# Image 0 written as im2col in four parts instead of two, and the experts' raw weights loaded later

## Chip, core and metric

The kernel runs on one core of a Trainium2 chip. The metric is the device time of one execution in microseconds; the time before is the median of three runs.

## The reference, cut to what matters

Four images of 64 channels and 56x56 pixels (fp32) go through four stages, one after the other:

```
x = L0(x)   # 3x3 conv, weights by sign only; the 576-long sum is cut into 36 groups of 16,
            # each divided by 16, clipped to [-16, 15] and rounded before they are added up,
            # then the total wraps to 8 bits and is scaled
x = L1(x)   # self-attention over 3136 pixels (query and key of width 8), plus x
x = L2(x)   # depthwise 3x3, batch norm, relu, cut; pointwise 64x64, batch norm, relu, cut
x = L3(x)   # router picks 2 of 8 experts; each: 3x3 conv 64->128, silu, 1x1 conv; plus shared 1x1 and x
```

The change is in the preparation of L0 for image 0, and in when L3's expert weights are prepared. In L0 each group of 16 terms is rounded by itself, so the products are not accumulated across the 576 terms; they come out as 18 steps of two groups for each quarter of the image, and each step is rounded on ScalarE and clipped on VectorE.

## The kernel before

**Layout.** An image stands on 128 partitions as two halves of 28 rows by 64 channels. Each half is cut into NSUB = 4 chunks of ROWS = 7 rows; SUB = 7 x 58 = 406 elements is one chunk with its padding columns. For L0 an fp32 pixel is split into PARTS = 3 bf16 numbers (a cast, the remainder, a cast, the remainder, a cast; `parts`), so that the products are exact.

**im2col through DRAM.** SyncE (SP) writes `parts`, shifted by each of the KK = 9 taps, into a DRAM scratch (`im2col<-parts`, L535 for image 0 and L546 for the others), and reads it back with 32 rows of the 576 by 3 parts on 96 partitions (`front<-im2col`, L560). One tile load is GROUP = 3 steps and three DMAs; a chunk has GROUPS = 6 loads, an image LOADS = 24 loads and STEPS = 72 steps. Loads rotate through SLOTS = 5 slots: load l waits until the steps of load l - 5 are done.

**The order of the start.** For image 0, `load_first(s)` brings the rows of x that `first_rows(s)` names, VectorE splits them (`first_split_rows`, L1259 and L1265, five operations), `first_im2col(s)` writes nine DMAs. There are two parts: s = 0 is chunks 0 and 1 (rows 0 to 16), s = 1 is chunks 2 and 3 (rows 17 to 29). SP runs a queue in program order (L611 to L620): x loads, the nine writes of part 0, loads 0 to 4, then loads 5 to 11 with the nine writes of part 1 strewn between them (two ahead of load 5, then one behind each load), the x of image 1, loads 12 to 23. Load 0 waits for all nine writes of part 0, load 12 for all nine of part 1. VectorE does the split of part 0 first, then turns the signs of L0's weights into `w0_lhs` (L1291 to L1306), then the split of part 1, and only then goes into the round of blocks.

**The round of blocks.** `image_round(-1)` runs on TensorE, ScalarE and VectorE in 72 blocks in the same order on each. Step j of image 0 is in block j x 58 // 72. A step is four matmuls (`main_step`, L945), a rounding on ScalarE (`round_step`, L749), a clip on VectorE (L1394), and four or five blocks later a sum on TensorE (`sum_step`, L959). PSUM holds two steps at a time (`ring_free`), the rounded values RING = 7. Behind the eighteenth step of a chunk come its result (L1401 to L1405), queries and keys (L973, L756, L1443) and values (L989). The small work of preparing all other weights is in the same blocks (`setup(m)`): blocks 0 to 7 have rows turned by TensorE and copied out by VectorE (`out_of`), where a job on TensorE waits for the copy of the job before the last (`prep_out`, two banks). In block 6 ScalarE issues the load of the experts' raw weights, 2304 KB (L851, `w1_raw`), and from block W1_AT = 26 on, in every second block, TensorE turns those of one of the E = 8 experts (L920, L923) and VectorE copies them into `table` (L1369, L1370). The table is read first when image 0's experts are chosen.

**After it.** Attention of image 0 begins when queries and keys of the image are there. While its 25 tiles run, GpSimd splits image 1 (`split`), for which it waits for x of image 1 and for all writes of image 0.

Of the kernel before, what the change touches and what calls it, by code (L numbers as in the profile page):

```python
# [28 lines left out]
ROWS = 7  # L29
CH = ROWS * W  # L30
NCH = H // ROWS
NSUB = NCH // 2
PITCH = W + 2
FLAT = H * PITCH
PADDED = (H + 2) * PITCH
HIN = HROWS + 2
# [5 lines left out]
KK = 9  # L42
# [10 lines left out]
LOADS = NSUB * GROUPS  # L53
SLOTS = 5
SUB = ROWS * PITCH
# [72 lines left out]

def first_rows(s):

    return (0, 2 * ROWS + 3) if s == 0 else (2 * ROWS + 3, HIN)


def step_block(b, j):
# [76 lines left out]
def build(nc, t_in, out):  # L211
    scratch = [nc.dram_tensor(f"im2col{i}", [2, KDIM, PARTS, HFLAT], BF16, kind="Internal").ap() for i in range(2)]
    im_by_tap = [s.rearrange("h (c k) p n -> k (h c) p n", k=KK) for s in scratch]
# [4 lines left out]
    with ExitStack() as ctx:  # L218
# [3 lines left out]
        def sem(name):  # L222
            return ctx.enter_context(nc.semaphore(name))
# [47 lines left out]
        parts = sb("parts", [P, PARTS, HPADDED + 2], BF16)  # L271
# [71 lines left out]
        prep_mm, prep_out, root_done = sem("prep_mm"), sem("prep_out"), sem("root_done")  # L343

        edges_zeroed, pads_zeroed = sem("edges_zeroed"), sem("pads_zeroed")
        x_first, im_first = [sem(f"x_first{s}") for s in range(2)], [sem(f"im_first{s}") for s in range(2)]
        first_split, first_parts = sem("first_split"), sem("first_parts")
        x_in, split_step, im_written = sem("x_in"), sem("split_step"), sem("im_written")
        tile_in = [sem(f"tile_in{s}") for s in range(SLOTS)]
# [153 lines left out]
            u, ex = divmod(k, TOPK)  # L503
            return ex, UNIT_AT[u], UNIT_PAIRS[u]

        W1_AT = 26
        prep_jobs = 3 + 1 + 1 + 2 + 3 + 1 + 2 * E

        def prep_bank(n):
# [5 lines left out]
        def _(sp):  # L515
            def load_first(s):

                lo, hi = first_rows(s)
                for h in range(2):
                    r0, r1 = (max(lo, 1), hi) if h == 0 else (lo, min(hi, HIN - 1))  # L520
                    y = r0 - 1 if h == 0 else r0 + HROWS - 1
                    sp.dma_start(xf[C * h:C * h + C, r0:r1, :].rearrange("c y x -> c (y x)"),
                                 x_flat[0:C, y * W:(y + r1 - r0) * W]).then_inc(x_first[s], 16)
# [6 lines left out]
            def first_im2col(s, lo=0, hi=KK):  # L530

                sp.wait_ge(first_parts, s + 1)
                for k in range(lo, hi):
                    at = (k // 3) * PITCH + k % 3 + 2 * SUB * s
                    sp.dma_start(im_by_tap[0][k][:, :, 2 * SUB * s:2 * SUB * s + 2 * SUB], parts[:, :, at:at + 2 * SUB])\  # L535
                      .then_inc(im_first[s], 16)

            def im2col(n):
# [10 lines left out]
            def load_tiles(n, lo, hi):  # L549

                for l in range(lo, hi):
                    at, (s, g) = n * LOADS + l, divmod(l, GROUPS)
                    if n == 0 and l in (0, LOADS // 2):
                        sp.wait_ge(im_first[s // 2], 16 * KK)
                    if n > 0 and l == 0:
                        sp.wait_ge(im_written, n * 32 * KK)
                    if at >= SLOTS:
                        sp.wait_ge(main_mm, GROUP * (at - SLOTS + 1))
                    for k in range(GROUP):
                        sp.dma_start(tiles[:, at % SLOTS, k], im_by_pair[n % 2][:, g * GROUP + k, :, SUB * s:SUB * s + SUB])\  # L560
                          .then_inc(tile_in[at % SLOTS], 16)
# [46 lines left out]
                    sp.dma_start(out_flat[e * C:e * C + C, HALF * h + at:HALF * h + at + n],  # L608
                                 shared[C * h:C * h + C].rearrange("p s n -> p (s n)")[:, at:at + n]).then_inc(out_done, 16)

            load_first(0)  # L611
            load_first(1)
            first_im2col(0)
            load_tiles(0, 0, 5)
            first_im2col(1, 0, 2)
            for l in range(5, 12):
                load_tiles(0, l, l + 1)
                first_im2col(1, l - 3, l - 2)
            load_x(1)
            load_tiles(0, 12, LOADS)  # L620
            for b in range(B):
                if b > 0:
                    copy_x3(b - 1)
# [32 lines left out]
        def _(pool):  # L656
# [45 lines left out]
            def split(n, k):  # L702

                at, i = divmod(k, 2 * PARTS - 1)
                part, take = divmod(i, 2)
                rows = slice(SPLIT_ROWS[at], SPLIT_ROWS[at + 1])
                if k == 0:
                    pool.wait_ge(x_in, n * 32)
                    if n == 1:
                        for s in range(2):  # L710
                            pool.wait_ge(im_first[s], 16 * KK)
                    else:
                        pool.wait_ge(im_written, (n - 1) * 32 * KK)
                if i > 0:
                    pool.wait_ge(split_step, SPLITS * (n - 1) + k)
                if take:
                    pool.tensor_tensor(xf[:, rows], xf[:, rows], part_px[part][:, rows], ALU.subtract).then_inc(split_step, 1)
                else:
                    pool.tensor_copy(part_px[part][:, rows], xf[:, rows]).then_inc(split_step, 1)
# [17 lines left out]
        def _(act):  # L737
# [90 lines left out]
            def image_round(b):  # L828
                ahead, e = b < B - 1, b - 1
                if b >= 0 and ahead:  # L830
                    round_step(b, 0)
                    round_step(b, 1)
                if e >= 0:
                    shared_silu(b, e, 0)
                    shared_silu(b, e, 1)
                for m in range(BLOCKS):
                    for j in MAINS[b][m] if ahead else ():
                        round_step(b, j)
                    if e >= 0 and m % BPP == HALF_DONE[0] + 1:
                        silu(e, m // BPP * 2)  # L840
                    if e >= 0 and m % BPP == 0 and m > 0:
                        silu(e, m // BPP * 2 - 1)
                    if b >= 0:
                        if m in (PLANS[b].relu, PLANS[b].relu + 1):
                            y_relu(b, m - PLANS[b].relu)
                        if m in PLANS[b].pw:
                            z_relu(b, PLANS[b].pw.index(m))
                        if m == PLANS[b].logit + 1:
                            router_exp(b)
                    elif m == 6:  # L850
                        act.dma_start(w1_raw, t_in["L3_conv_w1"].rearrange("e h c a b -> h e c (a b)")).then_inc(w1_in, 16)  # L851
                    elif m == 10:
                        act.wait_ge(var_ready, 1)
                        act.activation(bn_r[:], bn_v[:], ACT.Sqrt).then_inc(root_done, 1)
                    for i in QK_AT[b][m - 1] if ahead and m > 0 else ():
                        if i < LAST_K:
                            second_part(b, i)
                    for i in QK_AT[b][m] if ahead else ():
                        first_part(b, i)
                    if ahead and LAST_K in QK_AT[b][m]:  # L860
                        second_part(b, LAST_K)
                        second_part(b, LAST_Q)
                if e >= 0:
                    silu(e, NCONV - 1)
# [7 lines left out]
            for m in range(UNIT_BLOCKS):  # L872
                k, n = divmod(m, BPU)
# [10 lines left out]
        def _(pe):  # L884
# [12 lines left out]
            def setup(m):  # L897
# [13 lines left out]
                if m == 6:  # L911
                    pe.wait_ge(w2_ready, 1)
                    job(*[lambda ps, e=e: pe.transpose(ps[:, C * e:C * e + C], w2_raw[:, e, :], ident[0:C, 0:C])
                          for e in range(E)])
                if m >= W1_AT and m % 2 == 0 and m < W1_AT + 2 * E:
                    e = (m - W1_AT) // 2
                    if e == 0:
# [326 lines left out]
        def _(dve):  # L1244
# [9 lines left out]
            def first_split_rows(s):  # L1254

                lo, hi = first_rows(s)
                dve.wait_ge(x_first[s], 32)
                for i in range(PARTS):
                    last = dve.tensor_copy(part_px[i][:, lo:hi], xf[:, lo:hi])  # L1259
                    if i == PARTS - 1:  # L1260
                        last.then_inc(first_parts, 1)
                        break
                    last.then_inc(first_split, 1)
                    dve.wait_ge(first_split, 4 * s + 2 * i + 1)
                    dve.tensor_tensor(xf[:, lo:hi], xf[:, lo:hi], part_px[i][:, lo:hi], ALU.subtract).then_inc(first_split, 1)  # L1265
                    dve.wait_ge(first_split, 4 * s + 2 * i + 2)

            n = [0]
# [32 lines left out]
            for g0 in range(0, NPAIR, 8):  # L1301
                k = min(8, NPAIR - g0)
# [10 lines left out]

            def setup(m):

                if m == 0:
                    dve.wait_ge(params_in, 16 * NLOADS)
                    dve.tensor_copy(rows_in[0:NARROW, C:P], rows_in[0:NARROW, 0:C]).then_inc(rows_ready, 1)
                    for a in range(3):
                        for p in range(3):  # L1320
                            dve.tensor_copy(rep8[:, a, p, :], ident[0:D, 0:D])
# [37 lines left out]
                if m == 7:  # L1359
# [6 lines left out]
                    link(dve.tensor_tensor(qk_bias_m[:], qk_bias[:], part_mask[:, :, 0], ALU.mult))  # L1366
                if m >= W1_AT and m % 2 == 0 and m < W1_AT + 2 * E:
                    e = (m - W1_AT) // 2
# [13 lines left out]
                if m in (20, 22):  # L1382
                    i = (m - 20) // 2
                    g, mean, be, bi = ((G1, ME1, BE1, DW_B), (G2, ME2, BE2, PW_B))[i]
# [330 lines left out]
            for m in range(UNIT_BLOCKS):  # L1715
                k, n = divmod(m, BPU)
# [28 lines left out]
```

## Time and profile before

| | |
|---|---|
| median of 3 runs | 1073.43 us (1071.67 to 1075.85) |
| the profiled execution | 1071.84 us |
| its span | 1070.0 us |
| mean granted TensorE clock | 0.969 |
| busy: PE, DVE, ACT, POOL | 87%, 76%, 77%, 15% of the span |
| first step of image 0 begins | 33.12 us |
| last step of image 0 begins | 122.35 us |

Busy shares are means over stages with different limits. In the slices of the page each digit is a fortieth of the span, 26.75 us, so the change lies in the first five of them. "DMA share" is the mean busy share of the core's 16 DMA engines; it can come out a little over 1 where packets overlap. A line such as `SPq L535` is SP's queue issuing a DMA, not the transfer itself.

### The profile page before, as it was taken

What the parts mean: (1) busy time and instruction counts of PE and PEld (TensorE: products, weight loads), DVE (VectorE), ACT (ScalarE), POOL (GpSimd) and SP (SyncE); (2) the same over time, 40 slices, a digit from 0 to 9 for tenths busy, and PEclk for the clock granted to TensorE, in tenths of its full rate; (3) what the DMA queues carried; (4) which work ended last, traced back from release to release, by engine and by line L of the source; (5) the groups of instructions that cost most, each with busy time, mean ns of one, the idle gap of its engine ahead of it and who ended that gap; (6) DMA issues with size and microseconds to landing.
All of it is one profiled execution on the core that took longest, in us unless ns stands there. A gap on an engine that the chain in (4) does not pass through costs nothing.

```text
span 1070.0 us, 20415 instructions
## 1 busy us (share of the span) xinstructions
PE 932.5 (87%) x7064; PEld 387.3 (36%) x7064; DVE 810.1 (76%) x2049; ACT 819.8 (77%) x1979; POOL 157.9 (15%) x296
## 2 busy tenths in 40 slices
PE   0669689998776899999889899989889899999997
PEld 0336333334332233344444333345344233334322
DVE  7457699996867999968555899968655799967544
ACT  0477799997876999987775899977776799972333
POOL 0000045221000352210000352210000122210200
PEclk9999989998898899999999899999999899999999
DMA  7996006903535069023430668113430600000600
GB/s 237 289 321 154 15 1 237 304 2 80 150 103 129 1 225 306 12 56 88 131 79 9 133 211 270 31 44 99 113 96 9 133 2 1 2 2 8 146 18 22
DMA packets 98918, 114.16 MB, mean 107 GB/s; under 512 B 8750, under 2 KB 94526, under 8 KB 98814
## 3 DMA queue, kind: packets, MB, share of 16 engines
q1 hardware_dynamic: 96352, 109.95, 36.7%
q10 hardware_dynamic: 2462, 2.89, 0.9%
q8 instruction: 56, 0.92, 0.4%
q14 instruction: 48, 0.39, 0.1%
HBM read 51.12 MB, written 48.11 MB: 93 GB/s over the span
## 4 chain that ended last, share of the span: by engine, by line
ACT 37%; PE 35%; issue 14%; DVE 9%; DMA 3%; SPq 1%; POOL 0%; DVEq 0%; ACTq 0%; POOLq 0%
ACT probs L772 26%; PE acc L1114 9%; PE work L945 6%; ACT rounded L749 4%; PE acc L1014 3%; PE acc L959 3%; DVE probs L1443 3%; ACT probs L756 3%; PE work L973 2%; PE work L1003 2%; PE acc L1108 2%; ACT factor L777 2%; PE acc L1130 2%; DMA front<-im2col 1%; DVE dw_y L1488 1%
## 5 line engine op out<-in xcount | busy, mean ns | idle before, releaser
L772 ACT ACTIVATE probs<-work,neg_max 128x448 f32<-128x448 f32 (+1 forms) x700 | 434.6, 648 | 10.7 <-DVE neg_max L1410 10.7
L1410 DVE TENSOR_REDUCE neg_max<-work 128x1 f32<-128x448 f32 (+1 forms) x700 | 393.3, 616 | 5.6 <-PE work L1003 5.6
L1014 PE MATMUL acc<-probs,rounded 128*64 128x448 f32 (+3 forms) x1600 | 334.2, 499 | 2.3 <-POOL rounded L700 2.2
L749 ACT ACTIVATE rounded<-work 128x784 int16<-128x784 f32 x288 | 225.9, 819 | 80.9 <-PE work L945 75.4
L1003 PE MATMUL work<-k,q 96*64 96x448 bf16 x1372 | 247.1, 379 | 23.1 <-ACT probs L772 10.7
L700 POOL TENSOR_TENSOR rounded<-v_bias,v_factor 128x256 f32<-128x256 f32 (+1 forms) x200 | 108.1, 562 | 799.4 <-DVE v_factor L1427 799.4
L945 PE MATMUL work<-front,w_lhs 96*64 96x392 bf16 x1152 | 152.9, 353 | 59.9 <-DVE probs L1443 23.5
L1394 DVE TENSOR_SCALAR rounded<-rounded 128x784 bf16<-128x784 int16 x288 | 101.9, 360 | 114.9 <-ACT rounded L749 113.6
L1003 PEld LDWEIGHTS work<-k,q 96*64 96x64 bf16 x1372 | 78.1, 108 | 284.0 <-ACT probs L772 272.5
L772 ACT ACTIVATION_READ_ACCUMULATOR probs<-work,neg_max 128x1 f32 (+1 forms) x700 | 153.9, 220 | 0.0
L1114 PE MATMUL acc<-x_hv,chosen 128*64 128x392 f32 x768 | 151.6, 494 | 0.7 <-DVE x_pad L1475 0.6
L1014 PEld LDWEIGHTS acc<-probs,rounded 128*64 128x64 f32 (+1 forms) x1600 | 117.0, 139 | 32.6 <-issue 7.9
L945 PEld LDWEIGHTS work<-front,w_lhs 96*64 96x64 bf16 x1152 | 60.7, 114 | 132.8 <-issue 40.0
L959 PE MATMUL acc<-rounded,sel 128*64 128x392 bf16 x576 | 90.3, 350 | 6.5 <-DVE probs L1401 3.3
L1114 PEld LDWEIGHTS acc<-x_hv,chosen 128*64 128x64 f32 x768 | 55.0, 136 | 39.9 <-issue 31.4
L809 ACT ACTIVATE probs<-acc,chosen 128x392 f32<-128x392 f32 x48 | 32.4, 674 | 45.7 <-PE acc L1114 45.6
L1488 DVE SCALAR_TENSOR_TENSOR dw_y<-x_pad,dw_w,dw_y 128x784 f32<-128x784 f32 x64 | 64.6, 1028 | 0.0
L1443 DVE SCALAR_TENSOR_TENSOR probs<-work,qk_bias,probs 96x784 f32<-96x784 f32 x30 | 30.7, 1029 | 33.6 <-ACT probs L756 33.4
L959 PEld LDWEIGHTS acc<-rounded,sel 128*64 128x64 bf16 x576 | 34.8, 115 | 52.3 <-issue 25.6
L756 ACT ACTIVATE probs<-work,qk_bias_m,part_mask 96x784 bf16<-96x784 f32 x30 | 29.8, 999 | 23.1 <-PE work L973 23.0
L764 ACT ACTIVATE probs<-probs,part_mask 96x784 bf16<-96x784 f32 x32 | 30.3, 946 | 7.9 <-DVE probs L1443 7.9
L973 PE MATMUL work<-x_pad,wqk 64*64 64x392 f32 x240 | 27.5, 534 | 7.5 <-ACT rounded L749 3.6
(220 smaller groups left out, 662.2 us busy)
## 6 DMA issues: line engine op xcount, KB each, us to landing
im2col<-parts SPq DMA_DIRECT2D x72, 609.0 KB, 7.6
front<-im2col SPq DMA_DIRECT2D x288, 152.2 KB, 2.9
x_hv<-x SPq DMA_DIRECT2D x24, 406.0 KB, 8.4
xf<-in_x SPq DMA_DIRECT2D x6, 406.0 KB, 9.9
out<-shared SPq DMA_DIRECT2D x24, 98.0 KB, 2.2
x_hv<-in_L_conv_w ACTq DMA_DIRECT2D x1, 2304.0 KB, 15.4
front<-x_pad SPq DMA_DIRECT2D x8, 203.0 KB, 4.1
front<-dw_y SPq DMA_DIRECT2D x8, 203.0 KB, 6.1
```

The source lines that it names most:

```text
L700: pool.tensor_tensor(v_scaled[0:rows, odd, lo:hi], vt, f, ALU.mult).then_inc(v_ready, 1)
L749: act.activation(rounded[:, m % RING], ring_banks(b, "main", m), ACT.Copy).then_inc(round_done, 1)
L772: act.activation(probs[0:rows, odd, u], work[0:rows, energy_bank(t % TURN, u), 0:KEYS], ACT.Exp, bias=neg_max[0:rows, odd, u:u + 1], accum ...
L945: mm = pe.matmul(out[C * half:C * half + C, h], w0_lhs[:, g, half, :], img[:, h, :, 0:W], start=True, stop=True)
L959: mm = pe.matmul(acc[C * h:C * h + C, l0_bank(b, s), 0:CH], sel[:], clipped[:, j % RING, h], start=(g == 0), stop=(g == NPAIR - 1))
L1003: mm = pe.matmul(work[r:r + C, energy_bank(t % TURN, u), 0:KEYS], queries[:, t * P + r:t * P + r + C], rhs, start=True, stop=True)
L1014: mm = pe.matmul(acc[C * h:C * h + C, s, 0:n], v_scaled[0:rows, odd, u, :], probs[0:rows, odd, u, at:at + n], start=(t == 0), stop=(t == N ...
L1114: mm = pe.matmul(acc[C * part:C * part + C, CONV_BANK + half, 0:CH], chosen[:, e % 2, ex, to:to + C], taps(src, slice(0, P), at, c + NSUB ...
L1394: dve.tensor_scalar(clipped[:, m % RING], rounded[:, m % RING], QMIN, QMAX, ALU.max, ALU.min)\
L1410: dve.tensor_reduce(neg_max[0:rows, t % 2, u:u + 1], work[0:rows, energy_bank(t % TURN, u), 0:KEYS], AX.X, ALU.max, negate=True).then_inc( ...
L1443: dve.scalar_tensor_tensor(out=rest[:, i % 2], in0=ring_banks(b, "qk", i)[0:QROWS], scalar=qk_bias[:, w:w + 1], in1=h1[:, i % 2], op0=ALU. ...
L1488: dve.scalar_tensor_tensor(out=dw_y[:, r0:r0 + n], in0=src, scalar=w, in1=dw_y[:, r0:r0 + n], op0=ALU.mult, op1=ALU.add).then_inc(tap_done, 1)
```

## The change

Image 0 goes through `load_first`, the split and `first_im2col` in four parts, one per chunk, instead of two. The parts are rows 0 to 9, 10 to 16, 17 to 23 and 24 to 29. A write DMA is 406 elements wide instead of 812, and there are 36 instead of 18. SP's order is new, and VectorE does the splits of parts 2 and 3 in blocks 4 and 13 of the round. The load of the experts' raw weights moves from block 6 to block 14, their turning from block 26 on to block 34 on.

```
 def first_rows(s):
-    return (0, 2 * ROWS + 3) if s == 0 else (2 * ROWS + 3, HIN)
+    return (ROWS * s + 3 if s else 0, ROWS * s + ROWS + 3 if s < NSUB - 1 else HIN)
...
-        W1_AT = 26
+        W1_AT = 34
...
             def first_im2col(s, lo=0, hi=KK):
...
-                    at = (k // 3) * PITCH + k % 3 + 2 * SUB * s
-                    sp.dma_start(im_by_tap[0][k][:, :, 2 * SUB * s:2 * SUB * s + 2 * SUB], parts[:, :, at:at + 2 * SUB])\
+                    at = (k // 3) * PITCH + k % 3 + SUB * s
+                    sp.dma_start(im_by_tap[0][k][:, :, SUB * s:SUB * s + SUB], parts[:, :, at:at + SUB])\
...
             def load_tiles(n, lo, hi):
...
-                    if n == 0 and l in (0, LOADS // 2):
-                        sp.wait_ge(im_first[s // 2], 16 * KK)
+                    if n == 0 and g == 0:
+                        sp.wait_ge(im_first[s], 16 * KK)
...
-            load_first(0)
-            load_first(1)
+            for s in range(NSUB):
+                load_first(s)
             first_im2col(0)
             load_tiles(0, 0, 5)
-            first_im2col(1, 0, 2)
-            for l in range(5, 12):
-                load_tiles(0, l, l + 1)
-                first_im2col(1, l - 3, l - 2)
+            first_im2col(1)
+            for s in (2, 3):
+                for l in range(6 * s - 7, 6 * s - 2):
+                    load_tiles(0, l, l + 1)
+                    first_im2col(s, 2 * l - 12 * s + 14, min(2 * l - 12 * s + 16, KK))
+                load_tiles(0, 6 * s - 2, 6 * s - 1)
             load_x(1)
-            load_tiles(0, 12, LOADS)
+            load_tiles(0, 17, LOADS)
...
-                    elif m == 6:
+                    elif m == 14:
                         act.dma_start(w1_raw, t_in["L3_conv_w1"].rearrange("e h c a b -> h e c (a b)")).then_inc(w1_in, 16)
...
             def setup(m):
+                if m in (4, 13):
+                    first_split_rows(2 if m == 4 else 3)
                 if m == 0:
```

Semaphores and GpSimd's wait for the writes of image 0 go over four parts instead of two.

## Rows read from the trace of the kernel before

**Rows 1.** Page: the span in 40 slices, DMA share in tenths.
```profile
DMA  7996006903535069023430668113430600000600
```
**Rows 2.** Timeline, first 36 us: start, us, engine, line, operation, output<-input, count.
```profile
0.80 2.49 SPq L522 DMA_DIRECT2D xf<-in_x  x4
...
6.03 1.15 DVE L1259 CAST parts<-xf 128x952 bf16<-128x952 f32 x1 [4.10 <-DMA xf<-in_x]
...
11.94 10.71 SPq L535 DMA_DIRECT2D im2col<-parts  x9
...
21.31 0.90 DVE L1259 CAST parts<-xf 128x728 bf16<-128x728 f32 x1
...
29.42 7.24 SPq L560 DMA_DIRECT2D front<-im2col  x15
```
**Rows 3.** Chain of waits in the first 130 us: start, us, what.
```profile
1.44 4.47 DMA xf<-in_x
...
21.33 8.07 DMA im2col<-parts
...
30.28 2.79 DMA front<-im2col
...
51.07 11.36 DMA front<-im2col
```
**Rows 4.** Waits of the first 132 us: us in total, times, longest.
```profile
PE work L945 <- DMA front<-im2col: 13.1, 2, 11.9
...
SPq L560 <- DMA im2col<-parts: 12.8, 2, 6.7
```
**Rows 5.** Stretches of 6 us; last two columns DMA share and GB/s.
```profile
54.00:60.00 6.00, 4.30 (x40) 1.78 (x40) 2.53 (x7) 5.99 (x10) 0.00 (x0) 1.00 1.06 372
...
78.00:84.00 6.00, 5.59 (x76) 4.73 (x74) 3.94 (x9) 3.81 (x5) 0.00 (x0) 0.94 1.14 250
```
**Rows 6.** DMA view of 165 to 193 us (only image 1's writes): GB/s in 40 slices.
```profile
GB/s 369 367 360 383 362 367 360 367 357 362 369 355 371 360 362 362 367 364 357 123 39 21 0 0 0 0 23 0 0 304 362 367 357 369 362 362 364 364 360 367
```
**Rows 7.** Page: DMA issues, KB of one, median us from issue to landing.
```profile
im2col<-parts SPq DMA_DIRECT2D x72, 609.0 KB, 7.6
front<-im2col SPq DMA_DIRECT2D x288, 152.2 KB, 2.9
...
x_hv<-in_L_conv_w ACTq DMA_DIRECT2D x1, 2304.0 KB, 15.4
```
**Rows 8.** Timeline of PE, steps of image 0 (four matmuls each), and one key product.
```profile
33.12 1.52 PE L945 MATMUL work<-front,w_lhs 96*64 96x392 bf16 x8 [11.92 <-DMA front<-im2col]
...
56.80 0.52 PE L945 MATMUL work<-front,w_lhs 96*64 96x392 bf16 x4
...
65.73 0.50 PE L945 MATMUL work<-front,w_lhs 96*64 96x392 bf16 x4
...
71.07 0.86 PE L945 MATMUL work<-front,w_lhs 96*64 96x392 bf16 x8 [0.73 <-DVE v_bias L1458]
...
81.17 0.85 PE L945 MATMUL work<-front,w_lhs 96*64 96x392 bf16 x8
...
101.04 0.86 PE L945 MATMUL work<-front,w_lhs 96*64 96x392 bf16 x8
...
110.17 0.89 PE L973 MATMUL work<-x_pad,wqk 64*64 64x392 f32 x8 [0.28 <-ACT rounded L749]
...
113.24 0.52 PE L945 MATMUL work<-front,w_lhs 96*64 96x392 bf16 x4 [1.39 <-DVE probs L1443]
...
116.07 0.86 PE L945 MATMUL work<-front,w_lhs 96*64 96x392 bf16 x8 [0.28 <-DVE v_bias L1458]
```
**Rows 9.** Timeline around block 4 and 5 of the round.
```profile
42.49 0.14 DVE L1344 COPY qk_bias<-acc 96x2 f32<-96x2 f32 x1
...
42.83 0.37 PE L908 MATMUL acc<-ident,x_pad 64*128 64x64 f32 x1
```
**Rows 10.** Timeline of ACT: the load of the raw weights, and a stretch without a gap.
```profile
46.11 0.45 ACTq L851 DMA_DIRECT2D x_hv<-in_L_conv_w  x1
...
54.41 7.46 ACT L749 ACTIVATE rounded<-work 128x784 int16<-128x784 f32 x10
```

More of the change, by code:

```diff
@@ L345, in build @@
         edges_zeroed, pads_zeroed = sem("edges_zeroed"), sem("pads_zeroed")
-        x_first, im_first = [sem(f"x_first{s}") for s in range(2)], [sem(f"im_first{s}") for s in range(2)]
+        x_first, im_first = [sem(f"x_first{s}") for s in range(NSUB)], [sem(f"im_first{s}") for s in range(NSUB)]
         first_split, first_parts = sem("first_split"), sem("first_parts")
@@ L709, in split @@
                     if n == 1:
-                        for s in range(2):
+                        for s in range(NSUB):
                             pool.wait_ge(im_first[s], 16 * KK)
```

## The prediction, made before the changed kernel was run

> **What bounds the kernel now.** The change touches only the start, so I read the page's slices first, then the chain of waits and the timeline of the first 130 us, and last the DMA view. The slices show the DMA engines 70% to 90% busy in the first three slices and 60% in the fourth [rows 1]; nowhere else are they so full for so long. The chain shows what stands ahead of the first step: the load of x lands at 5.91 us, five operations of VectorE split it, nine writes are issued from 11.94 on and the last lands at 29.40, the first tile load is there at 33.07 [rows 2, 3]. TensorE sits idle 11.9 us for it [rows 4]. After that it waits for a tile load once more, for 1.2 us (13.1 less 11.9) [rows 4]: load 8, which lands at 62.43 after 11.36 us in the queue [rows 3]. Else the round goes by the engines: ScalarE makes ten roundings in 7.46 us where nothing disturbs it [rows 10]. So the start has two limits close together, the round's own work and the DMA queue. Everything behind the round follows it in a row, so what the round gains or loses is gained or lost at the end.
>
> **Prices.** A write of 609.0 KB (623.6 kB) [rows 7] at the 364 GB/s that writes alone reach [rows 6] takes the 16 engines 1.71 us. A tile DMA of 152.2 KB (155.9 kB) [rows 7] at 250 GB/s [rows 5] takes 0.62 us. The raw weights (2304 KB, 2.36 MB) [rows 7] at the 372 GB/s of a mixed stretch [rows 5] take 6.3 us; they landed 15.4 us after issue [rows 7], so they hold 6.3 / 15.4 = 41% of the engines while they run. Test on load 8: ahead of its end stand 27 tile DMAs (16.7 us), five writes (8.6) and the raw weights (6.3), 31.6 us; measured from 29.42 [rows 2] to 62.43 it is 33.0. So I add 1.4 us for start and landing.
>
> The unknown is the write of half the width. It has as many pieces as before (128 partitions x 3 parts = 384), of 812 B instead of 1624. If time goes by bytes it is 0.86 us. A tile DMA has 192 pieces of 812 B, so by its price 384 cost 1.24 us; if a piece costs the same whatever its length it stays 1.71. The whole-width write is the nearest row in direction and in both ends, the tile DMA only in length. I take 0.98, a third of the way from 0.86 to 1.24, and keep 0.86 and 1.71 as ends. Four halves then cost 35.3 us of DMA time instead of 30.8: the change adds DMA work in the one place where the queue is full.
>
> The Trainium skill (DMA: Bandwidth & Descriptors, How a descriptor splits into AXI transactions) says that a piece not starting on a 256 B boundary also pays for the bytes below its start. By that a half piece would take some 54% of a whole one, an estimate of 0.92 us per write, and the sum below would gain 1.6 us more or so. The tile DMAs, whose pieces start as unevenly, cost 0.62 us against the 0.46 that the rule would make, so for reads the trace doesn't bear it out. For writes no run yet shows it; its result lies inside the forecast's own range below.
>
> **The change, part by part.** (1) x of part 0 is 10 rows instead of 17. Its bounds are no gain and 1.8 us (7/17 of the 4.47 that the load takes in the chain [rows 3]); I take the middle, 0.9. Eight issues instead of four hold SP till about 5.8 (0.62 each [rows 2]), which the split covers. (2) The split runs over 560 elements instead of 952. 952 take 1.15 us and 728 take 0.90 [rows 2], so 560 take 0.74: five save 2.1. The first write is issued at 8.9. (3) Nine writes took 29.42 - 11.94 = 17.5 us: 15.4 of transfer and 2.1 of landing. Now 9 x 0.98 + 2.1 = 10.9, so load 0 goes out at 19.9, 9.5 us earlier, and the first step at 23.6. The weights' signs take VectorE 9.3 us from 8.9 on and part 1's split 3 us: done at 21.3, still ahead.
>
> (4) VectorE's split of part 2 (7 rows, 392 elements, 0.56 us by the same line, five make 2.9 with gaps) was once hidden ahead of the first step and now stands in block 4. Behind it are the copies at 42.49, and TensorE's job at 42.83 waits for the first of them [rows 9]; TensorE runs in order, so all steps behind wait too. I take 2.7 us lost (bounds 0 and 2.9). The split of part 3 in block 13 (2.6 us) delays clips; a sum comes some five steps (3.7 us at 0.75) behind its step and its clip ends about 1.9 behind, so 1.8 are covered: 0.6 lost (0 to 2.6). (5) By the engines alone the round is then 9.5 - 2.7 - 0.6 + 1.2 (the stall for load 8, if it goes) = 7.4 us earlier.
>
> (6) The queue. Ahead of load 9's end stand 30 tile DMAs (18.6 us), the 9 writes of chunk 1 and 8 of chunk 2 (16.7) and the 1.4: 19.9 + 36.7 = 56.6 without the raw weights. Those go out after step 18. It began 23.7 us behind the first one (56.80 less 33.12 [rows 8]; the L945 rows between hold 18 steps), so now at 23.6 + 23.7 + 2.7 = 50.0, its rounding done near 51, instead of 46.11 [rows 10]. Taking 41% from 51 on they push load 9 to 60.5. Step 27 stood at 65.73 [rows 8]: 5.2 us earlier. Load 10 the same way: 59.4 becomes 65.2 against 71.07 [rows 8], 5.9. Later loads have more room: load 14 comes at 79.0 where its step 42 was at 86.8, and the rest is free of writes. So load 9 ends last, and 5.2 of the 7.4 us are left.
>
> (7) Turning the raw weights moves eight blocks back, eight jobs as before. Their price on the path: 15 steps from 81.17 take 19.9 us with six jobs and two key or query products, 15 from 101.04 take 15.0 with none and one [rows 8]; a product costs about 2.3 (113.24 less 110.17, less a step), so a job costs (4.9 - 2.3) / 6 = 0.4. Four more fall behind step 42, 1.6 us, within load 14's room. They arrive near 66 and are wanted near 80. (8) x of image 1 is issued behind load 16 instead of load 11; GpSimd wants it only in attention, beyond 130 us. The new waits of loads 6 and 18 have the writes landed: load 6's nine are in near 39.5, and queued behind it are chunk 2's writes, already priced.
>
> Sum: 1071.84 - 5.2 = 1066.6 for the profiled execution. The median of the runs is 1.6 above that execution, so I forecast 1073.43 - 5.2 = 1068.2.
>
> **Rivals.**
> A. *Writes go by bytes (0.86 us).* The first step comes 10.6 us earlier, load 9 some 3 us sooner, and the engines' limit (8.5) and the queue's (8.3) meet: 1065.2. For it: writes run steadily at 364 GB/s, near the highest rate in the trace [rows 6]. Against: tile DMAs of the same length run at 250 [rows 5].
> B. *The queue runs late because short pieces cost more.* One mechanism: 26 half writes stand ahead of load 9's end, so each 0.1 us more per write costs 2.6 us or more. At 1.18 us the gain is nil; at the tile price of 1.24 it is 1.6 us slower, 1075.0; at 1.4, 5.7 slower; at the full 1.71, 14 slower, 1087 (load 10 would come at 85). For it: the 250 GB/s, and that the queue is already full. Against: those are reads from DRAM, and the mix with writes ran at 372.
> C. *The start gains and the setup blocks eat it.* Blocks 0 to 7 are a chain of small jobs between TensorE and VectorE; parameters land late behind the writes, splits 2 and 3 cost their full 5.5 us, and the raw weights hold load 9 their full 6.3: gain about 1 us, 1072.4. For it: VectorE's place in that chain [rows 9]. Against: in the blocks behind them it has gaps.
>
> **How the numbers follow.** Forecast 0.42 (its own range 1066.5 to 1070.5), A 0.28, C 0.20, B 0.10. A measurement of this kernel can tell about 0.5%, 5.4 us, from no change. The forecast stands at that bound: 0.18 of its 0.42 is beyond, with A's 0.28 faster 0.46; B beyond it 0.08; the rest, 0.46, is within. The range goes from A with a little more room, 1064.0, to B at the tile price, 1075.0.
>
> **What would show it.** The first step at 23.6 (19 to 30 at the ends); nine writes of part 0 in 10.9 us; GB/s while they run (near 320 by my price, 364 by bytes, 250 by pieces); SP's landing of loads 8 to 10 and whether TensorE waits for them; a gap of 2.7 us on TensorE behind block 4. I am wrong if TensorE waits for no load behind the first (A), or if the steps near load 10 stand later than 71 us (B).

## The result, and the profile after

The changed kernel takes 1082.91 us (median of 4 runs) against 1073.33 for the kernel before on the same chip: a ratio of 1.0084, 95% interval 1.0054 to 1.0114. It is 9.6 us slower where 5.2 us faster was forecast, and the time lies outside the range.

The page of the changed kernel, with its span, the granted TensorE clock and the DMA share in 40 slices (compare [rows 1]):

```profile
span 1082.8 us, 20450 instructions
...
PEclk9959979999969699999999899999999899999999
DMA  7999106822537068213430666204340500000600
```

The third slice (54 to 81 us) stands at half the clock; the kernel before had 9 there. Next, the timeline of SP's queue: start, us, line, operation, count (compare [rows 2]):

```profile
8.02 7.60 SPq L535 DMA_DIRECT2D im2col<-parts  x9
22.22 7.24 SPq L560 DMA_DIRECT2D front<-im2col  x15
29.50 8.26 SPq L535 DMA_DIRECT2D im2col<-parts  x9
...
48.59 1.31 SPq L560 DMA_DIRECT2D front<-im2col  x3
```

The first write goes out at 8.02 (8.9 forecast), the first tile load at 22.22 (19.9 forecast, 29.42 before). Load 6, which waits for chunk 1's nine writes, goes out only at 48.59; the writes were issued from 29.50 on. The chain of waits names the two transfers that hold the start (start, us, what; compare [rows 3]):

```profile
36.44 12.13 DMA im2col<-parts
...
64.22 9.72 DMA front<-im2col
```

TensorE's and SP's waits in the first 132 us (us in total, times, longest; compare [rows 4]):

```profile
PE work L947 <- DMA front<-im2col: 20.1, 6, 8.4
...
SPq L560 <- DMA im2col<-parts: 14.6, 4, 6.6
```

Behind the first load TensorE waits for a load five times more, 11.7 us in all (20.1 less 8.4), where it was once and 1.2 us. The steps (L947 now, L945 before; compare [rows 8]):

```profile
25.71 1.52 PE L947 MATMUL work<-front,w_lhs 96*64 96x392 bf16 x8 [8.44 <-DMA front<-im2col]
...
38.15 0.37 PE L910 MATMUL acc<-ident,x_pad 64*128 64x64 f32 x1 [2.66 <-DVE qk_bias L1348]
...
51.01 1.52 PE L947 MATMUL work<-front,w_lhs 96*64 96x392 bf16 x8 [3.33 <-DMA front<-im2col]
...
68.46 0.87 PE L947 MATMUL work<-front,w_lhs 96*64 96x392 bf16 x4 [5.31 <-DMA front<-im2col]
...
73.99 0.86 PE L947 MATMUL work<-front,w_lhs 96*64 96x392 bf16 x4 [0.29 <-DMA front<-im2col]
...
104.58 0.86 PE L947 MATMUL work<-front,w_lhs 96*64 96x392 bf16 x8
...
123.33 0.86 PE L947 MATMUL work<-front,w_lhs 96*64 96x392 bf16 x8 [0.36 <-DVE v_bias L1462]
```

Counting four matmuls to a step, the start of each step against the kernel before gives the course of the loss:

| step (load) | before | after | difference | what stands there |
|---|---|---|---|---|
| 0 (0) | 33.12 | 25.71 | -7.4 | the smaller first part |
| 8 (2) | 45.20 | 39.69 | -5.5 | part 2's split in block 4 |
| 15 (5) | 53.13 | 51.01 | -2.1 | wait for load 5, 3.3 us |
| 24 (8) | 62.47 | 68.46 | +6.0 | waits for loads 6, 7, 8 |
| 27 (9) | 65.73 | 73.99 | +8.3 | the low point |
| 51 (17) | 101.04 | 104.58 | +3.5 | no turning in blocks 26 to 33 |
| 66 (22) | 116.07 | 123.33 | +7.3 | four turning jobs more |

So 7.4 us were gained, 1.9 lost in block 4 (the job at 38.15 that waits 2.66 us answers to [rows 9]), 13.8 lost between steps 8 and 27, 4.8 won back and 3.7 lost again. Of the 13.8, waits for loads 5 to 9 are 11.7 (1.1 in the kernel before). SP's im2col of image 1, the first thing on its queue behind the round, is issued at 169.80 instead of 162.33. So 7.5 us are lost in the start of these two executions, whose spans differ by 12.8.

Next, stretches of 6 us (us of each engine's busy time, then clock, DMA share, GB/s; compare [rows 5]). The first line is from the kernel before, the others from the changed one:

```profile
36.00:42.00 6.00, 5.38 (x27) 2.49 (x29) 5.39 (x48) 3.79 (x5) 0.00 (x0) 1.00 1.10 309
...
36.00:42.00 6.00, 3.50 (x21) 2.17 (x23) 4.12 (x15) 1.18 (x2) 0.00 (x0) 1.00 1.22 183
42.00:48.00 6.00, 5.66 (x40) 2.74 (x36) 3.10 (x17) 4.29 (x6) 0.00 (x0) 1.00 1.05 206
...
54.00:60.00 6.00, 3.30 (x20) 1.57 (x22) 3.31 (x9) 3.00 (x4) 0.00 (x0) 0.50 1.13 200
60.00:66.00 6.00, 3.15 (x18) 1.12 (x16) 2.99 (x11) 2.45 (x3) 0.00 (x0) 0.50 1.09 285
66.00:72.00 6.00, 3.18 (x20) 1.56 (x24) 0.73 (x2) 2.15 (x3) 0.00 (x0) 0.50 1.08 369
```

The DMA engines are busy all the time (share over 1) and move only 183 to 206 GB/s in the three stretches between 36 and 60 us that are full of half-width writes, where the same stretches moved 309 to 372 before. A piece is the run of bytes that a DMA writes in one place, here 812 B of a row in DRAM; each takes longer. From 54 to 72 us TensorE waits and runs at the lower clock level (0.50): the four matmuls of a step take 0.86 us there, against 0.52 in [rows 8]. It had the upper level for a moment: TensorE ran out of work at 47.7, waited for load 5 until 51.0, and from 50 us on the column shows about 0.50. (For the first stretches read the matmuls and not the clock column: up to 46 us here, and up to 51 in the kernel before, a step's four take 0.86 to 0.87 us where the column says 1.00.)

### The profile page after: what moved, and what is told of

Read it like the earlier page. It is cut to its first block, busy times and chain, and to the rows that moved or that the text cites. A ratio compares the mean times of both kernels' runs of the same rounds, so it can differ in the third digit from the quotient of the medians.

```text
span 1082.8 us, 20450 instructions
## 1 busy us (share of the span) xinstructions
PE 946.8 (87%) x7064; PEld 391.9 (36%) x7064; DVE 810.4 (75%) x2059; ACT 820.7 (76%) x1979; POOL 157.9 (15%) x296
## 4 chain that ended last, share of the span: by engine, by line
ACT 37%; PE 34%; issue 14%; DVE 8%; DMA 4%; SPq 2%; POOL 0%; DVEq 0%; ACTq 0%; POOLq 0%
ACT probs L774 26%; PE acc L1116 9%; PE work L947 6%; ACT rounded L751 4%; PE acc L1016 3%; DVE probs L1447 3%; PE acc L961 2%; ACT probs L758 2%; PE work L975 2%; DMA im2col<-parts 2%; PE acc L1110 2%; ACT factor L779 2%; PE work L1005 2%; DMA front<-im2col 2%; PE acc L1132 1%
## 5 line engine op out<-in xcount | busy, mean ns | idle before, releaser
L947 PE MATMUL work<-front,w_lhs 96*64 96x392 bf16 x1152 | 158.5, 365 | 61.8 <-DVE probs L1447 22.3
L947 PEld LDWEIGHTS work<-front,w_lhs 96*64 96x64 bf16 x1152 | 62.9, 117 | 137.8 <-issue 39.8
L961 PE MATMUL acc<-rounded,sel 128*64 128x392 bf16 x576 | 93.6, 362 | 6.5 <-DVE probs L1405 3.3
## 6 DMA issues: line engine op xcount, KB each, us to landing
x_hv<-in_L_conv_w ACTq DMA_DIRECT2D x1, 2304.0 KB, 16.3
```

The lines of the kernel that those rows point to most:

```text
L947: mm = pe.matmul(out[C * half:C * half + C, h], w0_lhs[:, g, half, :], img[:, h, :, 0:W], start=True, stop=True)
L961: mm = pe.matmul(acc[C * h:C * h + C, l0_bank(b, s), 0:CH], sel[:], clipped[:, j % RING, h], start=(g == 0), stop=(g == NPAIR - 1))
```

## Experiments

The theory after the result: a half-width piece is dear, and the queue is late by that. What makes it dear was open. Theory 1: a piece that begins and ends inside a row of the DRAM scratch is dear. Theory 2: a write is dear when it is mixed with tile loads. Theory 3: a short piece is dear by its length alone.

**1. All writes in a row.** Splits 2 and 3 moved ahead of the round, and:

```
-            first_im2col(0)
-            load_tiles(0, 0, 5)
-            ...
+            for s in range(NSUB):
+                first_im2col(s)
+            load_tiles(0, 0, 17)
```

> The changed kernel, but the splits of all four parts stand ahead of the round on VectorE, and SP issues all 36 half-width writes in a row before any tile load. It prices a half-width write with no tile load near it, chunk by chunk. Theory 1 (the ends of a piece): chunks 0 and 3, whose pieces have one end at the edge of a DRAM row, go at 330 to 350 GB/s (9 writes in 8 to 9 us), chunks 1 and 2, whose pieces begin and end inside the row, at about 190 (9 writes in 14 to 15 us); all 36 in 45 us. Theory 2 (mixing with tile loads, or something else of that time, makes them slow): all four chunks near 340, 36 writes in 33 us. Theory 3 (length alone): all four near 255, 43 us, with no step between chunks. The total is later than both kernels by 10 to 25 us in any case.

Stretches of this kernel with nothing but writes of chunks 1 and up:

```profile
22.00:24.00 2.00, 0.00 (x0) 0.00 (x0) 1.90 (x5) 0.00 (x0) 0.00 (x0) 1.00 1.07 309
24.00:28.00 4.00, 0.00 (x0) 0.00 (x0) 1.10 (x3) 0.00 (x0) 0.00 (x0) 1.00 1.12 241
28.00:32.00 4.00, 0.00 (x0) 0.00 (x0) 0.00 (x0) 0.00 (x0) 0.00 (x0) 1.00 1.12 233
32.00:36.00 4.00, 0.00 (x0) 0.00 (x0) 0.00 (x0) 0.00 (x0) 0.00 (x0) 1.00 1.12 228
36.00:40.00 4.00, 0.00 (x0) 0.00 (x0) 0.00 (x0) 0.00 (x0) 0.00 (x0) 1.00 1.13 233
```

Only the first 2 us of chunk 1 are fast. From 24 to 48 us it is 226 to 241 GB/s without a step between chunks: a half write (311.8 kB) costs 1.36 us at 230 GB/s with no tile load near it. Theory 1 as I put it, with chunk 3 as fast as chunk 0, fell. Theory 2 isn't needed for this price. Nor does it explain why the changed kernel is slower still: from 34 to 37.8 us no tile load is under way there (load 4 has landed at 33.62, load 5 goes out at 37.80), and the engines move 201 GB/s. Total 1104.65 us in its one run, as the tile loads begin at 49.88.

**2. Pieces that begin on 64 B.** The changed kernel with a scratch of its own for image 0, in which a chunk takes 416 elements (832 B) of a row:

```
+    first = nc.dram_tensor("im2col_first", [2, KDIM, PARTS, NSUB, 416], BF16, kind="Internal").ap()
...
-                    sp.dma_start(im_by_tap[0][k][:, :, SUB * s:SUB * s + SUB], parts[:, :, at:at + SUB])\
+                    sp.dma_start(first_by_tap[k][:, :, s, 0:SUB], parts[:, :, at:at + SUB])\
```

> The changed kernel, but image 0 has a DRAM scratch of its own in which each chunk of a row takes 416 elements (832 B, 13 x 64 B) instead of 406, so that every piece begins on a 64 B boundary; all else the same. Theory 1 (the ends of a piece): the nine writes of chunk 1 and those of chunk 2 go at 300 GB/s or more instead of 190, load 8 comes some 8 us sooner, step 24 stands near 58 to 60 us instead of 68.5, and the total falls by 5 to 9 us, to 1074 to 1078. Theory 2 (mixing or the time) and theory 3 (length): the rate stays as it is, step 24 near 68, total 1080 to 1084.

1071.59 us, ratio to before 0.998 (0.9954 to 1.0005): no slower than before. Each against the kernel before as measured beside it, the changed kernel takes 9.6 us more and this one 1.4 less. Its stretches at the same places:

```profile
36.00:42.00 6.00, 5.58 (x33) 3.25 (x35) 3.33 (x19) 1.66 (x3) 0.00 (x0) 1.00 1.12 300
42.00:48.00 6.00, 4.20 (x34) 1.87 (x32) 2.35 (x11) 5.64 (x8) 0.00 (x0) 1.00 1.04 293
...
54.00:60.00 6.00, 2.58 (x26) 0.80 (x21) 4.51 (x16) 3.52 (x5) 0.00 (x0) 1.00 1.05 345
```

300 and 293 GB/s instead of 183 and 206. Step 24 stands at 53.70 (68.46 in the changed kernel), earlier than I expected. This edit alone takes away the loss, so where the pieces begin is what made the queue late. The edit also lets the tile loads begin on 64 B, but those run alike either way: 260 GB/s in the changed kernel (24 to 28 us) and 254 to 260 in run 5 (52 to 60). Load 9 is still 4.3 us late on TensorE: the raw weights' load is issued at 49.78 and stands in front.

**3 and 4. The two halves of the change by themselves.** Four parts with the weights as before (`W1_AT = 26`, load in block 6), and two parts with the weights late (`W1_AT = 34`, block 14).

> Only the four parts: the load of the raw weights is back in block 6 and their turning begins in block 26 again. If the late turning costs on the path (steps 54 to 64 lost 3.7 us in the changed kernel), the total falls by 2 to 4 us, to 1079 to 1081, and the four parts alone explain 6 us of the loss. If the raw weights' 6.3 us of DMA hurt more where they were (ahead of load 5 to 7), it stays at 1083 or rises.

> Only the weights: the kernel before with their load in block 14 and their turning from block 34 on. If the four parts are the cause of the loss, this is 1072 to 1076 (the stall for load 8 is gone, the late turning costs 1 to 3 us). If the move of the weights is the cause, it is 1079 or more.

Four parts alone: 1079.13 us, ratio 1.0053 (1.0026 to 1.0080). Late weights alone: 1079.14, ratio 1.0046 (1.0027 to 1.0065), more than the 1072 to 1076 that I gave it, and in the branch that I had named for the weights as the cause. So each half costs by itself, and the loss is not the dear piece alone: run 2 makes up for its late turning with a round that is 7.8 us ahead at step 51 (93.24 against 101.04) and 3.7 at step 69. In the traces of runs 3 and 4 the round ends 3.5 and 1.8 us later (step 69 at 124.22 and 122.54 against 120.75). With late weights the stall for load 8 is gone (one of 1.1 us for load 12 at 79.42 is new) and step 51 comes 1.9 us sooner, then 3.7 us are lost up to step 69: the jobs that the earlier blocks were rid of stand on the path of the later ones. The rest of run 4's loss is not in the start of its profiled execution: that one, at 1074.27, is the fastest of its ten and has a mean clock of 0.961, where the ten average 0.954.

**5. The price of an aligned half write.** Run 1 with the scratch of run 2.

> The run with all 36 half-width writes in a row, now into the scratch whose pieces begin on 64 B boundaries. It prices an aligned half write with no tile load near it. If the beginning of a piece sets its price, chunks 1 to 3 go at 320 to 345 GB/s (9 writes in 8.2 to 8.8 us) instead of 230 (12.2 us), and the last of the 36 is issued near 38 us instead of 49.8. If the aligned kernel was faster for another reason (other DRAM addresses, tile loads), the rate stays near 230.

```profile
24.00:28.00 4.00, 0.00 (x0) 0.00 (x0) 1.32 (x4) 0.00 (x0) 0.00 (x0) 1.00 1.02 318
28.00:32.00 4.00, 0.00 (x0) 0.00 (x0) 0.00 (x0) 0.00 (x0) 0.00 (x0) 1.00 1.00 321
32.00:36.00 4.00, 0.00 (x0) 0.00 (x0) 0.00 (x0) 0.00 (x0) 0.00 (x0) 1.00 1.03 326
```

320 GB/s, 0.97 us for a half write: the 0.98 of my sum, but only for pieces that begin on 64 B. The same pieces from the places of the changed kernel take 1.36. Length is the same in both, so theory 3 fell too. One run, 1090.73 us.

**6 and 7. Can the four parts win?** Run 2 with the weights early again; and run 2 with them as eight DMAs in blocks 8 to 22, turned from block 26 on:

```
+                    if b < 0 and m in W1_LOADS:
+                        e8 = W1_LOADS.index(m)
+                        act.dma_start(w1_raw[:, e8], t_in["L3_conv_w1"][e8].rearrange("h c a b -> h c (a b)"))\
+                           .then_inc(w1_part[e8], 16)
```

> Four parts, aligned scratch, and the raw weights back in block 6 with their turning from block 26. The late turning cost 3.5 to 4 us in each of the two runs that have it (steps 51 to 69), so steps 51 to 69 lose nothing now; against that the weights' 6.3 us of DMA come ahead of loads 5 to 8. If the turning is what counts: step 69 at 113 to 116 us (120.8 before), total 1065 to 1069. If the DMA queue counts more: stall at loads 5 to 8, step 69 at 117 to 119, total 1070 to 1073.

> As the run before, but the raw weights are loaded as eight DMAs of 288 KB, one expert in every second block from block 8 to 22, turned from block 26 on. In the aligned kernel one DMA of 2304 KB held up load 9 for 4.3 us. If that stall comes from one large transfer in front of small ones, it goes: no wait for a load over 1.5 us behind the first, step 69 at 111 to 114 us, total 1062 to 1067. If it is the DMA time as such, it stays near the run before.

1072.59 us, ratio 0.9989 (0.9955 to 1.0022), and 1071.77, ratio 0.9960 (0.9926 to 0.9994): the first can't be told from the kernel before, the second is 0.4% faster at an interval that nearly touches 1. Step 69 is at 117.38 and 118.02, 3.4 and 2.7 us before the 120.75 of the kernel before, while step 0 is 10.0 and 9.1 us before it. The early turning does not help in itself: run 2 needs 23.8 us from step 51 to step 69 and run 6 19.7, but from step 30 to 51 run 2 needs 27.0 and run 6 31.0. Spreading the weights did not take the waits away: behind the first load TensorE still waits 2.9 us for load 8 and 0.2 for load 9. But the DMA is not shown to be the limit: in run 6 the waits behind the first load come to 1.4 us, and 6.6 of the 10.0 us are lost. The granted clock is lower there as well, here run 6 from 48 us on:

```profile
48.00:54.00 6.00, 4.47 (x26) 1.83 (x24) 3.77 (x10) 3.39 (x6) 0.00 (x0) 0.50 1.10 336
...
66.00:72.00 6.00, 5.17 (x28) 1.52 (x24) 3.28 (x7) 4.05 (x5) 0.00 (x0) 0.50 1.11 330
```

In the kernel before it is 1.00 up to 72 us. What each of the two takes of the gain, no run tells.

**8. The start put off.** Does a shifted start alone lower the clock later on?

```
+            link(dve.memset(table[:], 0.0))
+            link(dve.memset(table[:, 0:2, :], 0.0))
```

> The kernel before with two fills of VectorE (some 7 us, 3.3 of them beyond the landing of x) ahead of its first split; nothing else. Step 0 and step 69 come 3.3 us later, give or take 1. If what the changed kernel loses behind the start (5 us in its profiled execution) comes with any shift of the start, the total rises by 5 to 8 us and the mean granted clock falls from 0.964 to about 0.955. If it comes from what the round itself looks like, the total rises by 3 to 4 us at the same clock.

Step 0 comes 3.4 us later. The total is 1075.69 against 1073.23, 2.5 us more, ratio 1.0011 (0.9978 to 1.0044), which includes no change; the mean clock of its ten runs is 0.963 against 0.962. The shift by itself did not lower the clock.

**9 and 10. Which boundary?** Run 1 with chunks of 408 elements (816 B, pieces begin on 16 B) and of 512 (1024 B, on 256 B).

> All 36 half-width writes in a row, into a scratch whose chunks take 408 elements (816 B): pieces begin on 16 B boundaries, only one chunk in four rows on 64 B. If 16 B is enough, chunks 1 to 3 go at 320 GB/s as with 64 B; if a whole 64 B line counts, near 230 to 250, as with the chunk pitch of 812 B.

> The same with chunks of 512 elements (1024 B): pieces begin on 256 B boundaries (and 4096 B between rows). If only the 64 B line counts, 320 GB/s as with 832 B. If a boundary of 256 B gives more, 340 GB/s or more. If the pitch of a row, a power of two, hurts, less than 300.

With 16 B:

```profile
24.00:28.00 4.00, 0.00 (x0) 0.00 (x0) 1.23 (x4) 0.00 (x0) 0.00 (x0) 1.00 1.13 242
28.00:32.00 4.00, 0.00 (x0) 0.00 (x0) 0.00 (x0) 0.00 (x0) 0.00 (x0) 1.00 1.12 216
...
36.00:40.00 4.00, 0.00 (x0) 0.00 (x0) 0.00 (x0) 0.00 (x0) 0.00 (x0) 1.00 1.12 306
40.00:44.00 4.00, 0.00 (x0) 0.00 (x0) 0.00 (x0) 0.00 (x0) 0.00 (x0) 1.00 1.12 311
44.00:48.00 4.00, 0.00 (x0) 0.00 (x0) 0.00 (x0) 0.00 (x0) 0.00 (x0) 1.00 1.13 237
```

With 256 B:

```profile
28.00:32.00 4.00, 0.00 (x0) 0.00 (x0) 0.00 (x0) 0.00 (x0) 0.00 (x0) 1.00 1.11 295
32.00:36.00 4.00, 0.00 (x0) 0.00 (x0) 0.00 (x0) 0.00 (x0) 0.00 (x0) 1.00 1.11 286
```

16 B gives 216 to 255 GB/s in some stretches and 306 to 311 in others. A row of that scratch is 3264 B = 51 x 64 B, so chunks 0 to 3 begin 0, 48, 32 and 16 B past a 64 B boundary in every row (not in one row of four, as expected above). The landings in the trace tell the chunks apart: the nine writes of chunk 1 land from 23.27 to 34.74 us, 1.43 us apart, those of chunk 2 by 43.30, 0.95 apart; chunk 3 is dear again (237 GB/s). So pieces on 32 B were as cheap as on 64 B, and those 16 or 48 B past it were dear, though this scratch is one of its own too. That is one chunk of one run. 256 B gives 269 to 299, less than 64 B. Whether that is the row pitch of 4096 B stays open. Single runs, 1100.09 and 1099.03 us.

**11. The kernel before, aligned.** Its two parts at 832 elements each:

```
+    first = nc.dram_tensor("im2col_first", [2, KDIM, PARTS, 2, 832], BF16, kind="Internal").ap()
```

> The kernel before (two parts, weights early), with image 0's two write parts at 832 elements (1664 B), so that each whole-width piece begins on a 64 B boundary; the second chunk of a part is read from an uneven place as before. Whole-width writes ran at 362 to 369 GB/s unaligned. If the beginning costs a fixed time per piece (about 14 ns by the half writes: 50 against 36 ns and a bit), 18 writes save some 6 us of DMA time, step 0 comes 2 to 3 us sooner and the total falls by 2 to 4 us. If whole pieces are bound by the bytes already, step 0 stays at 33 us and the total at 1072 to 1074.

1070.09 us against 1072.61, ratio 0.9972 (0.9955 to 0.9989): 0.3% faster than the kernel before. The nine writes of part 0 take 16.7 us to the first tile load (11.80 to 28.49) instead of 17.5, so a whole-width piece gains some 5%, not the fixed time that I supposed. TensorE waits for a load once, the first (11.4 us); the stall for load 8 is gone, and step 69 stands at 118.24, 2.5 us sooner.

**12. The kernel before with the weights spread.**

> The kernel before with the raw weights as eight DMAs in blocks 8 to 22; nothing else. If one large transfer in front of load 8 made the 1.2 us stall, it goes, step 69 comes 1 to 2 us sooner, total 1071 to 1073. If not, no change.

1073.48 us against 1072.61, ratio 1.0005 (0.9987 to 1.0024). The second wait is gone, but the first load came 0.65 us later in that profile; no change in the total that can be told from nothing.

## Why the prediction was wrong, step by step

*What bounds the start* held: the engines' work and the DMA queue, close together. So did the sign of the risk: rival B, at 0.10, is what came, and its condition (1.18 us per half write) was passed.

*(1) and (2)*, x and split: the first write at 8.02 against 8.9, a little better than the sum.

*(3)*, the nine writes of part 0: 14.2 us (8.02 to 22.22) against 10.9. In run 3, with the same writes, it is 13.2, and in run 2 11.8 (7.94 to 19.74), so 1.4 to 2.4 of the 3.3 went with where the pieces begin. Beside the writes, 0.38 MB of weights and parameters moved (queue 10, 8 to 22 us), for which the sum had no term. *(4)*, the split in block 4: TensorE's idle 2.66 us stands in front of the very job that was named, and the steps lose 1.9 us against 2.7. The 0.6 for block 13 did not show: in run 2, which waits for no load there, steps 15 to 18 take 3.67 us as before.

*(6)* is the step that failed, by the term "I take 0.98". The choice between 0.86 and 1.24 was made by direction and length, and what decides was missing: where a short piece begins. The whole-width pieces began off 64 B as well, at row starts (multiples of 16 B) and 1624 B behind them, and hardly paid for it: on 64 B they gain 5% (run 11). Halved, three chunks in four begin inside a row at 812, 1624 and 2436 B, none of them on 16 B, and such a write costs 1.36 us alone (run 1), above the tile price. In the changed kernel the nine writes of chunk 1 land from 35.57 to 48.57 us, 1.6 apart (1.06 in run 2, 31.83 to 40.28). Run 5 shows 0.97 for the same bytes from a 64 B boundary, and run 2 shows that the loss goes with it. By my own line for B, 26 half writes ahead of load 9 at 1.36 would give 5.2 - 26 x 0.38 = 4.7 us slower, at 1.6 some 11 slower; step 27 is 8.3 us later than before. Why a write costs more in the changed kernel than in run 1, no run told.

The second term of (6), the weights' 41% of the engines, was too small at its place. In the changed kernel they were issued at 55.67 and landed 16.3 us later, much as before. But from 63 to 70 us their queue has 73% of the engines' time and 1.99 of 2.73 MB, and step 24 waits 5.3 us. In run 2, with cheap writes, they still hold load 9 for 4.3.

*(7)* was mis-sized and put in the wrong place. Four turning jobs behind step 51 cost 3.7 us (from +3.5 to +7.3 in the table; 3.7 in run 4, 4.1 between runs 2 and 6), 0.9 each and not 0.4. I had subtracted a key product at 2.3 us from one stretch, as if it cost the same with turning beside it. And load 14's room did not pay for it: behind step 27 TensorE waits for no load, so nothing hides the jobs. Late weights alone make the kernel before slower (run 4).

*(5)*, 7.4 us by the engines alone, can't be read off directly, and no run reached it: with cheap writes, runs 2, 6 and 7 keep 3.7, 3.4 and 2.7 us at step 69 of 9.5, 10.0 and 9.1 at step 0. So cheap writes alone do not give the 5.2 us of the forecast: run 2 is 1.4 below the kernel before. The sum took the engines at the pace of the kernel before; in these runs the granted clock falls to 0.50 to 0.58 at some point between 48 and 72 us, where the kernel before has 1.00.

*The rest behind the start.* Of the 12.8 us between the two traces, 5.3 come later. 3.8 of these are there when SP issues the im2col of image 2 (388.50 against 377.18): in that round the clock is at 0.50 from 306 to 324 us, and in the kernel before at 0.72 to 1.00 from 298 to 316. Over the 25 runs of the kernel before beside runs 1 to 4 the time falls 5.2 us for each 0.01 of mean granted clock (0.955 to 0.969, correlation -0.94); the runs spread over 8 us. The profiled execution of before, at 0.969, was at the good end, which makes the two traces differ by 12.8 us in the span where the medians differ by 9.6. Of the kernels run four times or more, those with four parts or late weights average 0.949 to 0.956, the others 0.961 to 0.968. For the changed kernel most of that is the start itself: from 48 to 78 us the clock averages 0.54, which takes some 0.013 off the mean, an estimate from those 30 of 1083 us. What in the later rounds answers to the start is open; run 8 shows no sign that a mere shift is it.

The Trainium skill (DMA: Bandwidth & Descriptors, How a descriptor splits into AXI transactions) has a piece that doesn't begin on a 256 B boundary pay for the bytes below its start. The runs agree that the beginning counts. They differ on the size and the boundary: uneven pieces of 812 B run at 230 GB/s where those on 64 B run at 320, 40% more. By that rule of the Trainium skill, an estimate, the two would differ by some 3% (126 against 96 B below the start on average). 256 B (269 to 299) was no better than 64 B, and the prediction's 0.92 us by the same rule met 1.36. The measurement decides here.

## What to carry to other kernels

Before a DMA to DRAM is cut smaller, look where each new piece begins, not only how long it is: here giving each piece of 812 B a room of 832 turned 230 GB/s into 320, and the loss of 9.6 us was gone. Start a pipeline earlier only if the queue behind it has room: a first step 7 us sooner was worth nothing, as loads 5 to 9 were late. Work that is moved behind the last wait for a load costs its full price there, here 0.9 us a job.

## What was not expected of the hardware

- A half write (311.8 kB in pieces of 812 B) takes 0.97 us from 64 B boundaries and 1.36 from the changed kernel's places. Pieces of 1624 B hardly care (16.7 against 17.5 us for nine writes and their landing). A fixed time added to each piece does not explain both.
- In run 9 a boundary of 32 B was as good as one of 64 B (0.95 us a write), and 16 B was not (1.43).
- The time of one and the same kernel goes with the mean granted clock over a spread of 8 us. Putting the start 3.4 us later left that mean as it was (run 8).
